# First experts' outputs added into two regions of token rows by the scatter itself

## The chip, the cores and the metric

One core of one Trainium2 chip runs the whole program in one launch. The metric is device time in microseconds (us) of one execution; the time before is the median of three runs. A profile of one further execution gives the durations that are read below. Engines: PE is TensorE (matrix multiply), PEld its weight loads, DVE is VectorE, ACT is ScalarE, POOL is GpSimd, SP is SyncE, which issues plain DMAs. GpSimd issues the indirect ones (scatters).

## The reference

The input `x` has 16 sequences of 128 tokens of 256 numbers (f32), 2048 tokens in all. Eight sublayers are added to it one after another, each times the tanh of a gate: attention, experts, attention, local attention layers, attention, experts, attention, a filter in the frequency domain. The change touches the second sublayer and what comes just before and after it:

```python
x = x + tanh(g_xattn[0]) * _L0_xattn_ref(_layernorm(x), ctx_1024, ctx_1024, mask, ...)
x = x + tanh(g_ffn[0])   * _L0_ffn_ref(_layernorm(x), gate_w, w1, w3, w2)
x = x + tanh(g_xattn[1]) * _L1_xattn_ref(_layernorm(x), ctx_1024, ctx_1024, W1, b1, W2, b2, gamma, beta)
...
# _L0_ffn_ref: 16 experts, each token goes to its 4 best
probs = softmax(x @ gate_w.T); topk_w, topk_idx = top_k(probs, 4); topk_w = topk_w / sum(topk_w)
expert_out = (silu(x @ w1[e]) * (x @ w3[e])) @ w2[e]
out[token] = sum over its 4 experts of topk_w * expert_out
```

## The kernel before

The program runs in phases, one after another, with a barrier between two of them. Within a phase each engine has its own list of instructions, written out in order by rounds (`each_round`: in round t a piece with offset o works on sequence t + o), and semaphores tie the engines together. An engine carries out its list in order: an instruction that waits holds up all that stand behind it on the same engine.

**L0x** (`heads_attention`) is the first attention; beside it the tokens are routed. For every two sequences VectorE picks the four best experts (`pick`), works out places (`places`), and in `shares` (lines 1310 to 1335) the weight of each expert for each token and, by a running count in four doubling steps, which of the token's four rows each expert's output is: the columns `D` to `D + E` of a row of `hr` hold weights, those from `D + E` on hold addresses of output rows. GpSimd then scatters each token's row of 288 numbers into the regions of its four experts in DRAM (`send`, line 419; 64 scatters of 128 rows). SyncE's list in L0x loads contexts, weights, and clears spare rows (`spare_rows`).

**L0f tiles** (`expert_tiles`) works through 79 tiles of 128 rows; all rows of a tile have one expert. Per tile SyncE loads the 128 rows (`xs`), TensorE transposes them, multiplies by `w1` and `w3` (`hidden`, line 3118), transposes the gated product and multiplies by `w2` (`down`, line 3140). ScalarE writes the weighted result to one of 12 buffers `ys` (`out`, line 3201). VectorE finds the output row of each of the 128 rows (`owned`, `paired`, `spotted`, lines 3321 to 3337), padding rows getting a row of their own per tile through `C_PAD`. GpSimd scatters `ys` to these rows of `outs` (line 3044): the tensor has one row for each of the 79 x 128 places of padding and then four for each token, so no two scatters write one row. A buffer of `ys` is used again 12 tiles later, after its scatter has landed (`r.s_out`). Ten of the 64 `send` scatters are still to do when the tiles begin; GpSimd does two behind each of the first five tile scatters. SyncE waits for all of them before it loads tile 24. The phase ends when GpSimd has seen every scatter land.

**L1x** (`single_attention`) goes over the 16 sequences. SyncE fetches the four rows of each of 128 tokens, 512 KB at a time, into one of three buffers `got` (`fetch`, line 458). From sequence 2 on GpSimd adds the second of the four to the first (`pairs`, line 2142), and TensorE adds the rest up by multiplying with the identity (`combine`, line 2169: four matmuls for the first two sequences, three afterwards). VectorE adds the sum to `X` and takes its statistics, GpSimd works out the inverse root (`root1`), ScalarE normalises (`hn`), and attention, a small MLP and two more normalisations follow (`root2` feeds ScalarE's `xn`, which TensorE turns in `turn_rows`; `root3` follows the output). The order within a round is, on TensorE: combine, turn_weights, turn_rows, turn_in, values, scores, hidden, output; on GpSimd: pairs, beta_rows, root1, root2, root3.

The second experts (L2f) use the same `expert_tiles` and `Route`, and stay as they are.

Of the kernel before, what the change touches and what calls it, by code (L numbers as in the profile page):

```python
# [21 lines left out]
P = 128  # L22
# [58 lines left out]
META = 2 * E  # L81
ROW = D + META

# [7 lines left out]
class Step:  # L91


    def __init__(self, n, parity, half):
        self.n, self.p, self.h = n, parity, half
# [290 lines left out]
class Route:  # L386


    def __init__(self, nc, ctx, sems, name, gate, which, unit, keep, ready=0):
# [16 lines left out]
        self.outs = nc.dram_tensor(f"outs_{name}", (TILES * P + NB * S * TOPK, D), F32).ap()  # L406
# [5 lines left out]
        self.s_empty, self.s_place = sem("emptied"), sem("place")  # L412

    def turned(self, n):
        n = n if self.keep else n % 2
        return self.xT[:, :, n * P:(n + 1) * P]

# [139 lines left out]
def heads_attention(nc, c, name, gate, mask=None, loads=(), route=None, gathered=None, store=None, given=None):  # L557
# [3 lines left out]
    with Phase(nc, name) as ph:  # L561
# [80 lines left out]
        def _(sp):  # L642
# [17 lines left out]

            def context_in(s):
                if s.n < G:
                    return
                after(sp, s_V, s.n - 1 - G)
                sp.dma_start(cT[:, s.p], c.dram["ctxT"][s.n]).then_inc(s_ctx[s.p], 16)
# [28 lines left out]
            if store is not None:  # L694
                c.dma(sp, "L3b", gbf[:, :], c.dram["row_L3f"].partition_broadcast(P))
            each_round([(mask_in, 6), (rows_in, 10)] * (mask is not None) + [(context_in, 3)] + [(get, 8)] * (gathered is not None)
                       + [(weights_in, 0)] + [(spare_rows, 0)] * (route is not None)
# [434 lines left out]
        def _(dve):  # L1132
# [34 lines left out]
            def bias_row(s):  # L1167
# [142 lines left out]
            def shares(s):  # L1310
# [10 lines left out]
                after(dve, r.s_sent[first % RING], 64 * (first // RING))  # L1321
                shared(nc.vector.tensor_tensor(w, ex[:, h, own], mark, ALU.mult), wait=False)
# [756 lines left out]
def single_attention(nc, c, gate, r, loads, given):  # L2079
# [4 lines left out]
    with Phase(nc, "L1x") as ph:  # L2084
        got, cT, cv = ph.sb("got", [P, 3, TOPK, D]), ph.sb("cT", [P, 3, KC, P]), ph.sb("cv", [P, 3, D])
# [14 lines left out]
         s_r2, s_xn, s_T2, s_x1, s_x1b, s_H, s_h1, s_o, s_st3, s_mv3, s_r3, s_t, s_out, s_pair) = ph.semaphores(  # L2100
            "gb g x st1 mv1 r1 hn xb T hT S mx exp pt pT v rs y st2 mv2 r2 xn T2 x1 x1b H h1 o st3 mv3 r3 t out pair")
        block = ph.block()
        LOW, HIGH = -4, NB + 4
        ALL_BY_PE = 2

        @block.sync
        def _(sp):
# [15 lines left out]
        def _(pool):  # L2123
# [825 lines left out]
def expert_tiles(nc, c, r, weights, glu, first, shared=False, loads=(), turned_next=False, behind=(), given=None):  # L2949
# [10 lines left out]
    with Phase(nc, r.name + "_tiles") as ph:  # L2960
# [76 lines left out]
        def _(pool):  # L3037
# [3 lines left out]
            for t in range(TILES):  # L3041
                pool.wait_ge(s_y, t + 1)
                pool.wait_ge(s_spot, t + 1)
                nc.gpsimd.indirect_dma_start(r.outs, bass.IndirectOffsetOnAxis(spot[:, t % YR:t % YR + 1], 0), ys[:, t % YR],  # L3044
                                             None).then_inc(r.s_out[t % YR], 16)
# [170 lines left out]
        def _(dve):  # L3216
# [117 lines left out]
            def spotted(t):  # L3334
                dve.wait_ge(s_pair, t + 1)
                after(dve, r.s_out[t % YR], 16 * (t // YR))
                nc.vector.tensor_tensor(spot[:, t % YR:t % YR + 1], pair[:, t % YR, 1:2], c.consts[:, C_PAD + t:C_PAD + t + 1], ALU.max).then_inc(s_spot, 1)  # L3337
# [57 lines left out]
def flamingo_stack(nc, dram, out):  # L3395
    with ExitStack() as ctx:
# [6 lines left out]
        with ExitStack() as first:  # L3403
            r = Route(nc, first, ctx, "L0f", 1, 0, UNIT_GLU, False, READY)
# [148 lines left out]
```

## Time and profile before

| | us |
|---|---|
| median of 3 runs | 1678.15 (1675.67 to 1680.81) |
| profiled execution | 1681.19 |
| its span (first to last instruction) | 1679.4 |

In the profiled execution L0x ends at about 213.5 us, the L0f tiles run from 214 to 358 us and L1x from 358.5 to about 460 us. The profile has views: busy time of each engine, groups of instructions by line with what ended the idle time before them, instructions in order of time, tables of stretches, and DMA issues with the time from issue to landing. In a row of the time view the columns are start, duration, engine, line, operation, output and inputs, and in brackets the engine's idle time just before and what ended it. "Issue" there means that the engine waited for nothing that the profile shows.

### The profile page before, as it was taken

The numbers are of one execution on the slowest core, as the hardware profiler recorded it, in microseconds if no ns is written. First come the engines' busy times: TensorE is split into PE (matmuls) and PEld (weight loads), VectorE is DVE, ScalarE is ACT, GpSimd is POOL, SyncE is SP. The second block draws the span as 40 slices with busy tenths as digits, with TensorE's granted clock in tenths as the row PEclk, the third lists the DMA queues.
The fourth block names the chain that finished last, engine by engine and source line by source line (L and its number), as shares of the span: only waits on it lengthen the run. The fifth ranks groups of instructions, "written<-read, shape, count | busy, mean of one in ns | idle before, by whom it ended". The sixth has DMA issues, their size and how long they took to land. (4 is left out here: it accounts for less than half of the span.)

```text
span 1679.4 us, 39434 instructions
## 1 busy us (share of the span) xinstructions
PE 1594.0 (95%) x12232; PEld 1275.1 (76%) x12245; DVE 1175.1 (70%) x3923; ACT 940.8 (56%) x2555; POOL 904.6 (54%) x1227
## 2 busy tenths in 40 slices
PE   6999889989889999999999999988998999989998
PEld 4777568867756777777787777767786888977886
DVE  4787766636757777777777777746887576646875
ACT  3677445537655666566665666527874244424453
POOL 2356576557655555554555545421477444457863
PEclk9999899999999999999999999999999999999999
DMA  4334177656134000000000000014443555542210
GB/s 146 104 111 120 66 231 223 180 198 226 52 111 156 4 5 4 6 4 5 4 4 6 5 4 4 6 52 136 155 171 107 176 142 151 148 144 91 65 43 27
DMA packets 83996, 150.84 MB, mean 90 GB/s; under 512 B 12208, under 2 KB 61584, under 8 KB 81616
## 3 DMA queue, kind: packets, MB, share of 16 engines
q1 hardware_dynamic: 70064, 108.71, 21.2%
q0 software_dynamic: 13728, 39.60, 6.5%
q8 instruction: 104, 1.70, 0.4%
q14 instruction: 100, 0.82, 0.2%
HBM read 90.12 MB, written 56.07 MB: 87 GB/s over the span
## 5 line engine op out<-in xcount | busy, mean ns | idle before, releaser
L2611 PE MATMUL L1f_psQ<-L1f_xT,arena 128*128 128x128 f32 x1408 | 174.0, 277 | 0.9 <-ACT L1f_xT L2689 0.9
L2478 POOL TENSOR_TENSOR L1f_pr<-L1f_pr,L1f_rs 128x512 f32<-128x512 f32 x64 | 66.6, 1040 | 200.2 <-DVE L1f_rs L2809 127.1
L2611 PEld LDWEIGHTS L1f_psQ<-L1f_xT,arena 128*128 128x128 f32 x1408 | 170.9, 193 | 4.5 <-ACT L1f_xT L2689 1.1
L2707 ACT ACTIVATE L1f_sg<-L1f_psQ,vec1f 128x128 f32<-128x128 f32 x192 | 63.4, 364 | 133.3 <-PE L1f_psQ L2611 133.2
L3044 POOL DMA_INDIRECT outs_L2f<-L2f_tiles_ys,L2f_tiles_spot x79 | 76.5, 968 | 96.2 <-DVE L2f_tiles_spot L3337 65.6
L2535 PE MATMUL L1f_psQ<-arena,L1f_hT 128*128 128x512 f32 x256 | 118.4, 605 | 0.6 <-ACT L1f_hT L2696 0.6
L2471 POOL TENSOR_TENSOR L1f_rn<-L1f_ss,L1f_root_c 128x8 f32<-128x8 f32 x64 | 104.5, 1641 | 11.2 <-DVE L1f_ss L2799 8.0
L2658 ACT ACTIVATE L1f_pr<-L1f_masked,L1f_mx 128x128 f32<-128x128 f32 x256 | 81.4, 390 | 42.9 <-DVE L1f_mx L2771 42.9
L2488 POOL TENSOR_TENSOR L1f_rot<-L1f_qn,L1f_sinT 128x256 f32<-128x256 f32 x128 | 104.4, 846 | 0.0
L1045 ACT ACTIVATE L0x_pr<-L0x_psS,L0x_nmx 128x128 f32<-128x128 f32 x256 | 75.6, 423 | 43.4 <-DVE L0x_nmx L1215 43.4
L3044 POOL DMA_INDIRECT outs_L0f<-L0f_tiles_ys,L0f_tiles_spot x79 | 75.9, 961 | 42.8 <-ACT L0f_tiles_ys L3205 34.1
L2848 DVE SCALAR_TENSOR_TENSOR L1f_hid<-L1f_psQ,vec1f,L1f_sg 128x128 f32<-128x128 f32 x192 | 61.2, 347 | 50.4 <-ACT L1f_sg L2707 49.8
L2622 PE MATMUL L1f_psB<-arena,L1f_hid 128*128 128x256 f32 x384 | 93.6, 380 | 0.0
L2535 PEld LDWEIGHTS L1f_psQ<-arena,L1f_hT 128*128 128x128 f32 x256 | 46.0, 189 | 52.0 <-issue 51.1
L3119 PE MATMUL L0f_tiles_psH<-arena,L0f_tiles_xT 128*128 x316 | 84.5, 391 | 0.6 <-issue 0.4
L1045 ACT ACTIVATE L2x_pr<-wide_L2f,L2x_nmx 128x128 f32<-128x128 f32 x256 | 74.7, 411 | 18.4 <-DVE L2x_nmx L1215 18.4
L3114 PE MATMUL wide_L2f<-L2f_tiles_xT,L2f_tiles_ws 128*128 128x128 f32 x632 | 84.0, 276 | 1.0 <-DVE L2f_tiles_xT L3313 0.6
L3141 PE MATMUL L2f_tiles_psY<-arena,L2f_tiles_aT 128*128 x316 | 81.1, 380 | 0.0
L3114 PEld LDWEIGHTS wide_L2f<-L2f_tiles_xT,L2f_tiles_ws 128*128 128x128 f32 x632 | 76.8, 192 | 2.4 <-issue 1.5
L423 POOL DMA_INDIRECT rows_L2f<-hr_L2f,place_L2f x64 | 64.8, 1012 | 19.5 <-issue 18.2
L444 POOL TENSOR_SCALAR var<-mv 128x1 f32<-128x1 f32 x80 | 18.5, 231 | 104.6 <-DVE mv L437 96.6
L423 POOL DMA_INDIRECT rows_L0f<-hr_L0f,place_L0f x64 | 63.6, 994 | 19.1 <-issue 16.2
(565 smaller groups left out, 4558.7 us busy)
## 6 DMA issues: line engine op xcount, KB each, us to landing
L0f_tiles_xs<-rows_L0f SPq DMA_DIRECT2D x79, 144.0 KB, 2.7
L2f_tiles_xs<-rows_L2f SPq DMA_DIRECT2D x79, 144.0 KB, 2.4
arena<-in_w_L2f SPq DMA_DIRECT2D x8, 1120.0 KB
arena<-in_w_L1f SPq DMA_DIRECT2D x8, 1088.0 KB, 7.2
L1x_got<-outs_L0f SPq DMA_DIRECT2D x16, 512.0 KB, 4.0
L3x_got<-outs_L2f SPq DMA_DIRECT2D x16, 512.0 KB, 3.7
arena<-in_w_L0f SPq DMA_DIRECT2D x8, 768.0 KB, 4.6
given_L2x<-hr_L0f SPq DMA_DIRECT2D x10, 512.0 KB, 3.0
```

What stands on the lines that cost most here:

```text
L423: nc.gpsimd.indirect_dma_start(r.rows, bass.IndirectOffsetOnAxis(r.place[:, n, j:j + 1], 0), r.hr[:, n % RING, :], None).then_inc(r.s_sent ...
L1045: ins = nc.scalar.activation(pr[:, s.p, g, j * P:(j + 1) * P], psS[:, g, j * P:(j + 1) * P], ACT.Exp, bias=nmx[:, s.p, 4 * g + j:4 * g + j ...
L2471: nc.gpsimd.tensor_tensor(rn[:, s.p, h], ss[:, s.p, h], root_c[:, 0:LH], ALU.pow).then_inc(s_rn, 1)
L2488: nc.gpsimd.tensor_tensor(to[:, w, i], of[:, w, o], sin, ALU.mult).then_inc(s_rot, 1)
L2535: mm = nc.tensor.matmul(out, hT[:, s.p, k], part(s, k * 3 * INNER + j * INNER, INNER), start=(k == 0), stop=(k == KC - 1))
L2611: mm = nc.tensor.matmul(out, w, xT[:, k], start=(k == 0), stop=(k == KC - 1), skip_group_check=True)
L2622: mm = nc.tensor.matmul(psB[:, 0:D], hid[:, u], part(s, UNITS_AT + u * UNIT_GLU + 2 * D, D), start=(u == 0), stop=(u == U - 1), skip_group ...
L2658: ins = nc.scalar.activation(pr[:, s.p, r, k * P:(k + 1) * P], masked[:, r, k], ACT.Exp, bias=mx[:, s.p, h:h + 1], scale=-1.0)
L3044: nc.gpsimd.indirect_dma_start(r.outs, bass.IndirectOffsetOnAxis(spot[:, t % YR:t % YR + 1], 0), ys[:, t % YR], None).then_inc(r.s_out[t % ...
L3114: mm = nc.tensor.matmul(psH[:, t % 2, m * P:(m + 1) * P], ws[:, t % 2, k * W + m * P:k * W + (m + 1) * P], xT[:, t % 2, k * P:(k + 1) * P] ...
L3119: mm = nc.tensor.matmul(psH[:, t % 2, 0:W], xT[:, t % 2, k * P:(k + 1) * P], c.arena[:, bass.ds(cols[t] + (first + k * W), W)], start=(k = ...
L3141: mm = nc.tensor.matmul(psY[:, t % 2, 0:D], aT[:, t % 2, i * P:(i + 1) * P], c.arena[:, bass.ds(cols[t] + (first + 2 * W + i * D), D)], st ...
```

## The change

`outs` of the first experts becomes two regions (`SUMS = 2`), each with 128 rows for padding and then one row a token (`SUMMED`). Tiles of even number scatter into the first region, those of odd number into the second, and the scatter adds to what is there (`compute_op=ALU.add`) in place of writing. Since two scatters that add to one region must not overlap in time, scatter t waits on GpSimd until scatter t - 2 has landed. Both regions are set to zero during L0x by 17 DMAs of 256 KB on SyncE's queue, and scatter 0 waits for these. `shares` needs no count of a token's experts any more: the address columns all hold the token's row. `spotted` takes the larger of that and the partition's number (the padding row), and adds the region's start. In L1x a fetch brings two rows a token (256 KB), the pair sum on GpSimd goes, and `combine` has two matmuls for every sequence.

```diff
+SUMMED = P + NB * S
+SUMS = 2
...
+def fetch_sums(sp, r, s, into, done):
+    rows = r.outs.rearrange("(i t) d -> t i d", i=SUMS)[P + s.n * S:P + (s.n + 1) * S]
+    sp.dma_start(into, rows).then_inc(done, 16)
...
+            def sums_cleared(s):
+                for i in [s.n] + [NB] * (s.n == NB - 1):
+                    row = i * 2 * P
+                    sp.dma_start(r.outs[row:row + 2 * P].rearrange("(i p) d -> p i d", i=2),
+                                 c.zero[:, 0:D].unsqueeze(1).broadcast_to([P, 2, D])).then_inc(r.s_cleared, 16)
...
-                       + [(weights_in, 0)] + [(spare_rows, 0)] * (route is not None)
+                       + [(weights_in, 0)] + [(spare_rows, 0)] * (route is not None) + [(sums_cleared, 0)] * (route is not None and route.summed)
...
+                    if r.summed:
+                        nc.vector.tensor_scalar(r.tokens[:, :], c.consts[:, C_TOKEN:C_TOKEN + NB], 1.0 / TOPK, float(P - TILES * P // TOPK),
+                                                ALU.mult, ALU.add)
...
+                if r.summed:
+                    shared(nc.vector.tensor_tensor(w, ex[:, h, own], mark, ALU.mult))
+                    shared(nc.vector.tensor_reduce(total[:, own], w, AXX, ALU.add))
+                    shared(nc.vector.reciprocal(total[:, own], total[:, own]))
+                    shared(nc.vector.scalar_tensor_tensor(r.hr[:, ring, D:D + E], w, c.gates[:, r.gate:r.gate + 1],
+                                                          total[:, own].unsqueeze(2).broadcast_to([P, size, E]), ALU.mult, ALU.mult),
+                           wait=False)
+                    nc.vector.tensor_copy(r.hr[:, ring, D + E:ROW], r.tokens[:, first:first + size].unsqueeze(2)
+                                          .broadcast_to([P, size, E])).then_inc(r.s_place, 1)
+                    return
...
-        got, cT, cv = ph.sb("got", [P, 3, TOPK, D]), ph.sb("cT", [P, 3, KC, P]), ph.sb("cv", [P, 3, D])
+        got, cT, cv = ph.sb("got", [P, 3, SUMS, D]), ph.sb("cT", [P, 3, KC, P]), ph.sb("cv", [P, 3, D])
...
-                fetch(sp, r, s, got[:, s.n % 3], s_got[s.n % 3])
+                fetch_sums(sp, r, s, got[:, s.n % 3], s_got[s.n % 3])
...
-            def pairs(s):
-                if s.n >= ALL_BY_PE:
-                    pool.wait_ge(s_got[s.n % 3], 16 * (s.n // 3) + 16)
-                    nc.gpsimd.tensor_tensor(got[:, s.n % 3, 0], got[:, s.n % 3, 0], got[:, s.n % 3, 1], ALU.add).then_inc(s_pair, 1)
...
-            each_round([(pairs, 3), (beta_rows, 1), (root1, 2), (root2, -1), (root3, -3)], LOW, HIGH)
+            each_round([(beta_rows, 1), (root1, 2), (root2, -1), (root3, -3)], LOW, HIGH)
...
-                after(pe, s_pair, s.n + 1 - ALL_BY_PE)
-                for j in range(TOPK):
-                    if j == 1 and s.n >= ALL_BY_PE:
-                        continue
-                    mm = nc.tensor.matmul(psG[:, 0:D], c.ident, got[:, s.n % 3, j], start=(j == 0), stop=(j == TOPK - 1))
+                for j in range(SUMS):
+                    mm = nc.tensor.matmul(psG[:, 0:D], c.ident, got[:, s.n % 3, j], start=(j == 0), stop=(j == SUMS - 1))
...
+                if r.summed:
+                    if t == 0:
+                        pool.wait_ge(r.s_cleared, 16 * (NB + 1))
+                    if t >= SUMS:
+                        pool.wait_ge(r.s_out[(t - SUMS) % YR], 16 * ((t - SUMS) // YR + 1))
+                    nc.gpsimd.indirect_dma_start(r.outs, bass.IndirectOffsetOnAxis(spot[:, t % YR:t % YR + 1], 0), ys[:, t % YR],
+                                                 None, compute_op=ALU.add).then_inc(r.s_out[t % YR], 16)
...
+                if r.summed:
+                    nc.vector.tensor_scalar(spot[:, t % YR:t % YR + 1], pair[:, t % YR, 1:2], c.consts[:, C_PART:C_PART + 1],
+                                            float(t % SUMS * SUMMED), ALU.max, ALU.add).then_inc(s_spot, 1)
```

## Rows read from the trace of the kernel before

**Rows 1.** The page's busy time of each engine: us, share, instructions.
```profile
PE 1594.0 (95%) x12232; PEld 1275.1 (76%) x12245; DVE 1175.1 (70%) x3923; ACT 940.8 (56%) x2555; POOL 904.6 (54%) x1227
```

**Rows 2.** Stretches: length, busy PE, PEld, DVE, ACT, POOL; clock, DMA share, GB/s.
```profile
80.00:186.00 106.00, 103.49 (x1058) 82.36 (x1056) 86.69 (x302) 74.22 (x251) 65.33 (x93) 1.00 0.35 110
...
277.00:356.00 79.00, 77.53 (x420) 65.92 (x420) 46.55 (x228) 43.44 (x141) 46.62 (x49) 1.00 0.58 171
390.00:440.00 50.00, 49.30 (x307) 41.63 (x306) 39.66 (x122) 36.17 (x112) 42.58 (x102) 1.00 0.53 173
```

**Rows 3.** Groups by line, 222 to 358 us: busy, mean ns; idle before, releasers.
```profile
L3044 POOL DMA_INDIRECT outs_L0f<-L0f_tiles_ys,L0f_tiles_spot x79 | 75.9, 961 | 42.8 <-ACT L0f_tiles_ys L3205 34.1 <-issue 4.6 <-DVE L0f_tiles_spot L3337 4.2
```

**Rows 4.** Order of time in the L0f tiles: tile 0, tiles 6 and 7, the last.
```profile
225.93 0.95 POOL L3044 DMA_INDIRECT outs_L0f<-L0f_tiles_ys,L0f_tiles_spot  x1 [1.09 <-ACT L0f_tiles_ys L3205]
...
246.13 0.96 POOL L3044 DMA_INDIRECT outs_L0f<-L0f_tiles_ys,L0f_tiles_spot  x1 [0.30 <-ACT L0f_tiles_ys L3205]
247.40 1.13 POOL L3044 DMA_INDIRECT outs_L0f<-L0f_tiles_ys,L0f_tiles_spot  x1 [0.30 <-issue]
...
354.48 0.47 ACT L3205 ACTIVATE L0f_tiles_ys<-L0f_tiles_psY,L0f_tiles_pair 128x256 f32<-128x256 f32 x1 [0.87 <-PE L0f_tiles_psY L3141]
355.23 0.96 POOL L3044 DMA_INDIRECT outs_L0f<-L0f_tiles_ys,L0f_tiles_spot  x1 [0.56 <-ACT L0f_tiles_ys L3205]
```

**Rows 5.** The view of tile `ys`: scatters' landings, all, then the last two.
```profile
DMA to landing us min/median/max: 2.4/3.1/5.3
...
DMA to landing us min/median/max: 2.4/2.4/2.4
```

**Rows 6.** DMA issues; then landings of `got` issued at 422.5, `cT` at 429.7.
```profile
L0f_tiles_xs<-rows_L0f SPq DMA_DIRECT2D x79, 144.0 KB, 2.7
...
DMA to landing us min/median/max: 3.6/3.6/3.6
...
DMA to landing us min/median/max: 2.1/2.1/2.1
```

**Rows 7.** TensorE in order of time, L1x: a steady round, then its drain.
```profile
410.21 1.46 PE L2176 MATMUL L1x_psG<-L1x_got,consts 128*128 128x256 f32 x6
...
411.73 0.44 PE L2213 MATMUL L1x_psX<-consts,L1x_xn 128*128 128x128 f32 x2
...
417.12 0.44 PE L2213 MATMUL L1x_psX<-consts,L1x_xn 128*128 128x128 f32 x2
...
443.55 0.44 PE L2213 MATMUL L1x_psX<-consts,L1x_xn 128*128 128x128 f32 x2 [0.80 <-ACT L1x_xn L2259]
...
448.17 0.44 PE L2213 MATMUL L1x_psX<-consts,L1x_xn 128*128 128x128 f32 x2 [0.50 <-ACT L1x_xn L2259]
```

**Rows 8.** GpSimd in order of time, the same round of L1x.
```profile
411.15 0.22 POOL L2131 TENSOR_SCALAR L1x_v<-L1x_mv 128x1 f32<-128x1 f32 x1
...
412.38 0.73 POOL L2145 TENSOR_TENSOR L1x_got<-L1x_got 128x256 f32<-128x256 f32 x1
413.06 0.73 POOL L2137 TENSOR_TENSOR X<-X,L1x_gb 128x256 f32<-128x256 f32 x1
...
416.17 0.26 POOL L2153 TENSOR_SCALAR L1x_n<-L1x_mv,L1x_r 128x1 f32<-128x1 f32 x1
```

**Rows 9.** TensorE in order of time, the opening of L1x.
```profile
358.56 2.96 PE L430 MATMUL L1x_psX<-causal,ident 128*128 128x512 bf16 x13 [1.10 <-PEq L175]
362.28 1.97 PE L2176 MATMUL L1x_psG<-L1x_got,consts 128*128 128x256 f32 x8 [0.75 <-DMA L1x_got<-outs_L0f]
```

**Rows 10.** VectorE in order of time, the last batch of `shares`, first and last.
```profile
211.82 0.19 DVE L1322 TENSOR_TENSOR L0x_weight<-L0x_ex,L0x_sel 128x32 f32<-128x32 f32 x1
...
213.28 0.19 DVE L1333 SCALAR_TENSOR_TENSOR hr_L0f<-L0x_count,consts 128x32 f32<-128x32 f32 x1
```

**Rows 11.** A stretch at the opening of the tiles (columns as in rows 2).
```profile
219.60:223.10 3.50, 3.47 (x9) 2.83 (x10) 1.03 (x7) 0.28 (x1) 2.59 (x4) 0.51 0.87 271
```

More of the change, by code:

```diff
@@ L386, with __init__ @@
 class Route:
-    def __init__(self, nc, ctx, sems, name, gate, which, unit, keep, ready=0):
+    def __init__(self, nc, ctx, sems, name, gate, which, unit, keep, ready=0, summed=False):
+        self.summed = summed
         self.name, self.gate, self.which, self.unit, self.keep, self.ready = name, gate, which, unit, keep, ready
@@ L405, in __init__ @@
         self.rows = nc.dram_tensor(f"rows_{name}", (E * REGION + SPARE * P, ROW), F32).ap()
-        self.outs = nc.dram_tensor(f"outs_{name}", (TILES * P + NB * S * TOPK, D), F32).ap()
+        self.outs = nc.dram_tensor(f"outs_{name}", (SUMS * SUMMED if summed else TILES * P + NB * S * TOPK, D), F32).ap()
         def sem(n):
@@ L412, in __init__ @@
         self.s_empty, self.s_place = sem("emptied"), sem("place")
+        if summed:
+            self.tokens = sb("tokens", [P, NB])
+            self.s_cleared = sem("cleared")
     def turned(self, n):
@@ L2099, in single_attention @@
         (s_gb, s_g, s_x, s_st1, s_mv1, s_r1, s_hn, s_xb, s_T, s_hT, s_S, s_mx, s_exp, s_pt, s_pT, s_v, s_rs, s_y, s_st2, s_mv2,
-         s_r2, s_xn, s_T2, s_x1, s_x1b, s_H, s_h1, s_o, s_st3, s_mv3, s_r3, s_t, s_out, s_pair) = ph.semaphores(
-            "gb g x st1 mv1 r1 hn xb T hT S mx exp pt pT v rs y st2 mv2 r2 xn T2 x1 x1b H h1 o st3 mv3 r3 t out pair")
+         s_r2, s_xn, s_T2, s_x1, s_x1b, s_H, s_h1, s_o, s_st3, s_mv3, s_r3, s_t, s_out) = ph.semaphores(
+            "gb g x st1 mv1 r1 hn xb T hT S mx exp pt pT v rs y st2 mv2 r2 xn T2 x1 x1b H h1 o st3 mv3 r3 t out")
         block = ph.block()
         LOW, HIGH = -4, NB + 4
-        ALL_BY_PE = 2
         @block.sync
@@ L3043, in _ @@
                 pool.wait_ge(s_spot, t + 1)
-                nc.gpsimd.indirect_dma_start(r.outs, bass.IndirectOffsetOnAxis(spot[:, t % YR:t % YR + 1], 0), ys[:, t % YR],
-                                             None).then_inc(r.s_out[t % YR], 16)
+                if r.summed:
[5 more added lines that the diff above has]
+                                                 None, compute_op=ALU.add).then_inc(r.s_out[t % YR], 16)
+                else:
+                    nc.gpsimd.indirect_dma_start(r.outs, bass.IndirectOffsetOnAxis(spot[:, t % YR:t % YR + 1], 0), ys[:, t % YR],
+                                                 None).then_inc(r.s_out[t % YR], 16)
                 if READ:
@@ L3336, in spotted @@
                 after(dve, r.s_out[t % YR], 16 * (t // YR))
-                nc.vector.tensor_tensor(spot[:, t % YR:t % YR + 1], pair[:, t % YR, 1:2], c.consts[:, C_PAD + t:C_PAD + t + 1], ALU.max).then_inc(s_spot, 1)
+                if r.summed:
+                    nc.vector.tensor_scalar(spot[:, t % YR:t % YR + 1], pair[:, t % YR, 1:2], c.consts[:, C_PART:C_PART + 1],
+                                            float(t % SUMS * SUMMED), ALU.max, ALU.add).then_inc(s_spot, 1)
+                else:
+                    nc.vector.tensor_tensor(spot[:, t % YR:t % YR + 1], pair[:, t % YR, 1:2], c.consts[:, C_PAD + t:C_PAD + t + 1],
+                                            ALU.max).then_inc(s_spot, 1)
             def weights_out(t):
@@ L3403, in flamingo_stack @@
         with ExitStack() as first:
-            r = Route(nc, first, ctx, "L0f", 1, 0, UNIT_GLU, False, READY)
+            r = Route(nc, first, ctx, "L0f", 1, 0, UNIT_GLU, False, READY, True)
             heads_attention(nc, c, "L0x", 0, mask=dram["mask"], loads=("L0f", "L1x"), route=r)
```

## Prediction

> **What bounds the kernel now.** I read the busy time first: TensorE is busy 95% of a span of 1679.4 us, GpSimd 54% [rows 1]. A change to GpSimd's scatters is therefore paid only where GpSimd becomes what others wait for, so I went by stages. In both stages that the change touches TensorE is busy at full clock: 77.53 of 79.00 us in the second half of the expert tiles, 49.30 of 50.00 in the middle of L1x [rows 2]. The groups of instructions of the tile stage then say what GpSimd does there: 79 scatters of 961 ns, with 42.8 us of idle time before them, most of it waiting for ScalarE's `ys`, that is for TensorE's tiles [rows 3]. The scatter is hidden now, with slack. What matters is how it is hidden: in the time order of GpSimd [rows 4] scatter follows scatter at as little as 1.27 us where tiles are waiting (246.13, 247.40), and nobody waits for a scatter to land until its buffer comes round 12 tiles later. The landings are 2.4, 3.1 and 5.3 us after issue (least, median, most), and 2.4 for the two at the very end [rows 5]. So several scatters are in flight at a time, and the latency costs nothing.
>
> **The new wait, the largest term.** Scatter t now waits on GpSimd for the landing of scatter t-2. Behind it in GpSimd's queue stand all later scatters (and, for the first five tiles, two sends a tile, which tile 24's load waits for); L1x waits for the last landing. The stage thus has two interleaved chains, and its pace is half of (landing + wake). The wake is 0.28 us: the last `ys` ends at 354.48 + 0.47 = 354.95 and its scatter starts at 355.23 [rows 4]. Up to tile 6 the sends keep the scatters apart (225.93 for tile 0, 246.13 for tile 6, 3.4 us a tile), so t-2 is some 6.7 us old and the wait is nothing. From tile 6 at 246.13 to tile 78 there are 72 tiles, 36 steps of a chain. With a landing of L the last scatter starts at 246.13 + 36 (L + 0.28), against 355.23 now; its own landing grows from 2.4 to L. The stage grows by 36 (L + 0.28) - 109.1 + (L - 2.4) = 37 L - 101.4. It is nothing while 36 (L + 0.28) is under 109.1, which is **L = 2.75 us**: from there the chain, and not TensorE, sets the end. The ring of 12 `ys` lets TensorE run ahead, but cannot hide this, as the end of the stage is the last scatter.
>
> What L will be no row shows, since nothing in this kernel adds as it scatters. The low end is the plain scatter in this stage, 3.1 (should the destination be read for nothing; below that only if the lighter traffic of a slower stage brings it to the 2.4 of the last two). The high end is a whole load ahead of a whole scatter: tile rows land 2.7 us after issue [rows 6], so 2.7 + 3.1 = 5.8. Between: the 128 KB that are read more. 512 KB of `got` land in 3.6 us and 128 KB of `cT` in 2.1 [rows 6], so 0.5 us per 128 KB; and GpSimd has a third access to describe for each row, so I add half of the 0.96 us that it spends on two [rows 3], 0.5. I take **L = 3.1 + 0.5 + 0.5 = 4.1**, which is nearer to the scatter's row than to the sum of load and scatter, because reading and writing of different rows need not take turns. The term is 37 x 4.1 - 101.4 = **+50.3 us**; the ends give 37 x 3.1 - 101.4 = +13.3 and 37 x 5.8 - 101.4 = +113.2.
>
> The rows show a scatter whose landing is mostly latency: 0.96 us of issue and 1.4 more for 128 KB [rows 4, 5]. The Trainium skill, page "DMA: Bandwidth & Descriptors", section "Rules for kernel authors", says that an accumulating DMA reads its destination and writes it later with nothing holding the bytes in between, so a second one on the same bytes has to wait for the first one's semaphore; that is the rule which speaks against this change, and no run here shows it yet. The same skill, page "Collectives: The Full Stack", section "The bandwidth ceiling: the fold count and why AG ≠ RS ≠ AR", says that the addition itself is free and only the second read costs, so that bytes moved take twice as long. By that alone L would be an estimated 3.1 + 0.5 = 3.6 and the term +31.8.
>
> **L1x gains.** A round at the steady state takes 5.39 us (TensorE's `psX` transposes at 411.73 and 417.12) [rows 7]. The combine falls from three matmuls (1.46 us in six records) to two, so by 0.49, and GpSimd's pair sum of 0.73 goes. Two loops run at this pace. TensorE alone: after 0.49 less it needs 4.90. The other goes over two rounds: from `psX` through TensorE's queue to the end of `output`, VectorE's statistics and GpSimd's root3, then pair sum, beta row, root1 and root2, ScalarE's `xn`, and `psX` two rounds on. GpSimd's part of it has almost no idle time, as the ends and starts of its row show [rows 8]. Two rounds of 5.39 lose about 0.7, so 5.04 a round. In the drain, with neither combine nor pair sum, the step is 4.62 (443.55 to 448.17) [rows 7], so 5.04 is no less than the machine can do. I take 0.35 us a round for 13 rounds, 4.5, and for the opening, where TensorE waits 0.75 us for a 512 KB fetch and then runs eight records of 1.97 us, for two sequences in turn [rows 9], 1.5 of at most 2.7. **L1x: -6.0**, between -3 (the loops hold) and -9 (0.49 x 14 and 2).
>
> **What is hidden, with its cover.** VectorE's `shares` falls from ten instructions to five: the last batch takes 211.82 to 213.47 now, before the barrier [rows 10]; five with three waits take about 1.2, so -0.4 there. In the other batches TensorE is busy 103.49 of 106.00 us and covers it [rows 2]; without that cover the gain is at most 8 x 0.25 = 2. The 17 clears are 4.5 MB on SP's queue ahead of the context loads, at about 0.35 us each to issue, in a stage whose transfers take 35% of the DMA engines [rows 2]; the loads run rounds ahead, so 0; if that fails, one load is late once, under 3 us. Scatter 0's wait for the clears is over long before 225.9. The new form of `spot` is one instruction for one: 0. SP's fetch is one issue as before: 0.
>
> **The clock.** TensorE will be done 12 tiles before the last scatter, 12 x 2.19 = 26 us of idle time. After short gaps in its work at the opening of the tile stage the granted clock was 0.51 for 3.5 us [rows 11]. The L1x opening then runs at the lower level of 1.2 GHz: its 2.96 us of spin [rows 9] become 5.9, past the fetch. I take +3, between 0 and +5.
>
> **Sum.** 50.3 - 6.0 - 0.4 + 3 = +46.9. The profiled execution took 1681.2 us (span 1679.4 and 1.8 around it), so 1728.1; it stands 3.0 above the median of 1678.15, so **1725 us**. The ends of this case: L = 3.1 gives 13.3 - 9 - 2.4 = +2, 1680; L = 5.8 gives 113.2 - 3 + 5 = +115, 1793.
>
> **Rivals.** (1) *The add lands in 2.75 us or less*: TensorE stays the bound of the tiles, only L1x's gain is left: -6.0 - 0.4, **1672 us**, faster (1667 to 1676 by the bounds). For it: late in the stage the two last landings were 2.4, and slower chains thin the traffic. Against it: the median of the plain scatter is already 3.1, and the add has a read on top. A landing of 2.8 to 3.0 gives no change that can be told (a measurement of this kernel tells 0.3%, 5 us). (2) *An engine cannot hold its eight rows* (128 rows on 16 engines), so that half of them read only after the others are read and written: 2.7 + 3.1 + 2.7 = 8.5, 37 x 8.5 - 101.4 = +213, less 3.4, **1885 us**. It decides from 5.8 on; nothing in the trace speaks for or against it. (3) *Descriptors, not landing*: if GpSimd's instruction doubles to 1.92 us, issue alone is 2.22 us a tile, 246.1 + 72 x 2.22 = 405.9, +50.7: about the forecast's time by another cause, told apart by the duration of the scatter's row. (4) The change does less than it says: two rows a token, but L1x's loops hold their pace. That is 6 more, 1731, within the forecast.
>
> **Chances.** The chain decides with L between 3.0 and 5.8: 69% (rival 3 is 10 of these). Rival 1: 12%. Landing 2.8 to 3.0: 8%. Rival 2 and anything over 5.8: 11%. So faster by over 0.3% 12%, within 0.3% 8%, slower 80%. The range reaches from rival 1's value to the upper bound of the forecast, 1671 to 1793; it leaves out rival 2 and half of rival 1. Without rival 1 the likeliest case's own range is 1680 to 1793.
>
> **What would show it.** GpSimd's idle time before the scatters should be ended by landings and no longer by ScalarE's `ys`; scatters should come at about 2.2 us from tile 6 on, with a landing near 4.1; TensorE's share of the tile stage should fall to some 75%, with ScalarE's `ys` waiting for `out` semaphores; L1x rounds should be near 5.0. If the scatters keep their 1.6 us, the landing is under 2.75 and the forecast is wrong at its first step. If GpSimd's instruction is much over 0.96 us, rival 3. If rounds of L1x stay at 5.4, the second loop was misread.

## The result, and the profile after

| | before, us | after, us |
|---|---|---|
| median (5 runs each) | 1680.54 (1675.67 to 1680.88) | 1749.33 (1744.86 to 1753.06) |
| ratio, 95% interval | | 1.042 (1.040 to 1.043) |
| profiled execution | 1681.19 | 1751.53 |
| its span | 1679.4 | 1749.6 |

The change costs 69 us by the medians; the forecast was +47 (1725, range 1671 to 1793). By the spans it is 70.2, and four moments of the two profiles say where it lies. The starts are those of GpSimd's scatters, SyncE's first fetch of L1x and VectorE's last add of `psG` to `X`.

| us from the start of the span | before | after | difference grows by |
|---|---|---|---|
| scatter of tile 0 | 225.93 | 221.84 | -4.1 |
| scatter of tile 6 | 246.13 | 246.69 | +4.7 |
| scatter of tile 78, the last | 355.23 | 424.50 | +68.7 |
| first fetch of L1x | 358.53 | 429.05 | +1.3 |
| last add of L1x | 438.59 | 508.44 | -0.7 |
| end | 1679.4 | 1749.6 | +0.3 |

So nearly the whole loss lies in the 72 tiles from tile 6 on, and L1x gives next to nothing back. First the busy time of each engine on the page of after, which answers to [rows 1], and then the table of stretches (columns as in rows 2: length, busy time of PE, PEld, DVE, ACT and POOL, granted clock, DMA share, GB/s).

```profile
PE 1608.5 (92%) x12209; PEld 1266.5 (72%) x12209; DVE 1168.6 (67%) x3884; ACT 942.1 (54%) x2555; POOL 944.7 (54%) x1213
```

```profile
80.00:186.00 106.00, 103.73 (x1059) 82.62 (x1059) 85.92 (x276) 74.77 (x253) 63.74 (x91) 1.00 0.44 138
246.70:424.50 177.80, 127.08 (x570) 88.79 (x568) 60.23 (x314) 60.84 (x189) 112.33 (x72) 0.94 0.67 113
345.00:424.00 79.00, 48.47 (x207) 32.15 (x204) 20.59 (x110) 21.74 (x68) 51.18 (x33) 0.87 0.58 86
409.60:433.50 23.90, 4.42 (x11) 1.61 (x12) 0.00 (x0) 1.49 (x2) 13.21 (x10) 0.50 0.48 77
440.30:447.10 6.80, 5.87 (x19) 3.97 (x20) 1.96 (x7) 2.59 (x7) 3.79 (x9) 0.50 0.85 283
470.00:520.00 50.00, 46.87 (x298) 39.14 (x297) 39.15 (x123) 38.11 (x118) 37.88 (x94) 1.00 0.34 101
```

The first line is L0x, where the clears went: its DMA share rose from 0.35 to 0.44 and TensorE is as busy as in [rows 2]. From tile 6 to the last scatter TensorE is busy for 127 of 178 us; in the last 79 us of it for 48.47, where the last 79 us of before had 77.53 [rows 2]. GpSimd is not full either, 112 of 178 us. Neither engine paces the stage; something between them does. The group of the scatters, to be set beside [rows 3] (line, engine, operation, tiles, count; then busy us and mean ns; then idle time ahead of them with what ended it):

```profile
L3071 POOL DMA_INDIRECT outs_L0f<-L0f_tiles_ys,L0f_tiles_spot x79 | 123.7, 1565 | 67.8 <-ACT L0f_tiles_ys L3235 29.2 <-DVE L0f_tiles_spot L3368 23.0 <-issue 10.2
```

The instruction itself grew from 961 to 1565 ns. The names behind the idle time mislead here: `ys` and `spot` of a tile were written, from tile 20 on, some 22 to 26 us before its scatter starts (TensorE runs about 10 tiles ahead). Only the end of the order of time, where nothing else is left to blame, names the landing. GpSimd in order of time, as in [rows 4] (start, duration, engine, line, operation, tiles, and in brackets the idle time before and what ended it):

```profile
244.77 1.61 POOL L3071 DMA_INDIRECT outs_L0f<-L0f_tiles_ys,L0f_tiles_spot  x1 [0.30 <-issue]
246.69 1.65 POOL L3071 DMA_INDIRECT outs_L0f<-L0f_tiles_ys,L0f_tiles_spot  x1 [0.31 <-issue]
...
387.15 1.56 POOL L3071 DMA_INDIRECT outs_L0f<-L0f_tiles_ys,L0f_tiles_spot  x1 [0.30 <-issue]
389.76 1.56 POOL L3071 DMA_INDIRECT outs_L0f<-L0f_tiles_ys,L0f_tiles_spot  x1 [1.05 <-ACT L0f_tiles_ys L3235]
391.75 1.56 POOL L3071 DMA_INDIRECT outs_L0f<-L0f_tiles_ys,L0f_tiles_spot  x1 [0.43 <-DVE L0f_tiles_spot L3368]
...
418.12 1.56 POOL L3071 DMA_INDIRECT outs_L0f<-L0f_tiles_ys,L0f_tiles_spot  x1 [0.99 <-DMA outs_L0f<-L0f_tiles_ys,L0f_tiles_spot]
420.12 1.56 POOL L3071 DMA_INDIRECT outs_L0f<-L0f_tiles_ys,L0f_tiles_spot  x1 [0.44 <-issue]
422.55 1.56 POOL L3071 DMA_INDIRECT outs_L0f<-L0f_tiles_ys,L0f_tiles_spot  x1 [0.87 <-DMA outs_L0f<-L0f_tiles_ys,L0f_tiles_spot]
424.50 1.56 POOL L3071 DMA_INDIRECT outs_L0f<-L0f_tiles_ys,L0f_tiles_spot  x1 [0.40 <-issue]
```

And the landings by the view of tile `ys` (all of them, beside [rows 5]; then the one issued at 387.15 alone; then the one issued at 420.12):

```profile
DMA to landing us min/median/max: 3.5/3.9/5.3
...
DMA to landing us min/median/max: 3.8/3.8/3.8
...
DMA to landing us min/median/max: 3.6/3.6/3.6
```

The trace holds the landings of 72 of the 79 scatters here, and of only 19 before the change, so the medians of 3.9 and 3.1 rest on unequal samples.

The scatter issued at 420.12 landed at 423.7, and the scatter two after it began at 424.50, about 0.8 us later. This time from the landing to the start of the scatter that waits for it is called the wake here. In the trace's unrounded times the least wake is 0.76 us from tile 6 on (67 scatters t for which the landing of t - 2 is recorded). 40 of the 67 begin within 0.8, and 19 others begin 0.30 us after the scatter before them ended. The last 8 begin 0.86 to 1.38 us after the landing, later than either moment gives. So, but for these 8, scatter t starts at the later of two moments: landing of t - 2 plus 0.76, or end of t - 1 plus 0.30. Two tiles take (424.50 - 246.69) / 36 = 4.94 us.

L1x on TensorE, beside [rows 7] and [rows 9]: the spin at its opening, the first two combines, then four steady rounds and the drain.

```profile
429.08 5.12 PE L442 MATMUL L1x_psX<-causal,ident 128*128 128x512 bf16 x13 [22.13 <-PEq L177]
434.04 1.03 PE L2198 MATMUL L1x_psG<-L1x_got,consts 128*128 128x256 f32 x4
435.75 1.10 PE L2198 MATMUL L1x_psG<-L1x_got,consts 128*128 128x256 f32 x4 [0.69 <-DVE X L2324]
...
482.81 0.44 PE L2235 MATMUL L1x_psX<-consts,L1x_xn 128*128 128x128 f32 x2
488.15 0.44 PE L2235 MATMUL L1x_psX<-consts,L1x_xn 128*128 128x128 f32 x2 [0.35 <-ACT L1x_xn L2281]
493.06 0.44 PE L2235 MATMUL L1x_psX<-consts,L1x_xn 128*128 128x128 f32 x2
498.38 0.44 PE L2235 MATMUL L1x_psX<-consts,L1x_xn 128*128 128x128 f32 x2 [0.33 <-ACT L1x_xn L2281]
...
513.54 0.44 PE L2235 MATMUL L1x_psX<-consts,L1x_xn 128*128 128x128 f32 x2 [0.80 <-ACT L1x_xn L2281]
518.16 0.44 PE L2235 MATMUL L1x_psX<-consts,L1x_xn 128*128 128x128 f32 x2 [0.50 <-ACT L1x_xn L2281]
```

Steady rounds alternate between 4.91 and 5.33 us, 5.12 on average, where they took 5.38. But the spin at the opening takes 5.12 us in place of 2.96, for the granted clock is 0.50 (of 2.4 GHz, so 1.2) from 409.6 to 433.5 and again from 440.3 to 447.1.

### The profile page after: what moved, and what is told of

It reads as the page before. It is cut to its first block and busy times, and to the rows that moved or that the text cites. A ratio compares the mean times of both kernels' runs of the same rounds, so it can differ in the third digit from the quotient of the medians.

```text
span 1749.6 us, 39339 instructions
## 1 busy us (share of the span) xinstructions
PE 1608.5 (92%) x12209; PEld 1266.5 (72%) x12209; DVE 1168.6 (67%) x3884; ACT 942.1 (54%) x2555; POOL 944.7 (54%) x1213
## 3 DMA queue, kind: packets, MB, share of 16 engines
HBM read 85.93 MB, written 60.52 MB: 84 GB/s over the span
## 5 line engine op out<-in xcount | busy, mean ns | idle before, releaser
L3071 POOL DMA_INDIRECT outs_L0f<-L0f_tiles_ys,L0f_tiles_spot x79 | 123.7, 1565 | 67.8 <-ACT L0f_tiles_ys L3235 29.2
L3074 POOL DMA_INDIRECT outs_L2f<-L2f_tiles_ys,L2f_tiles_spot x79 | 76.5, 969 | 96.4 <-DVE L2f_tiles_spot L3371 65.9
L3149 PE MATMUL L0f_tiles_psH<-arena,L0f_tiles_xT 128*128 x316 | 88.0, 402 | 13.4 <-issue 11.5
L3144 PEld LDWEIGHTS wide_L2f<-L2f_tiles_xT,L2f_tiles_ws 128*128 128x128 f32 x632 | 76.9, 192 | 3.2 <-DVE L2f_tiles_ws L3382 1.9
L3368 DVE TENSOR_SCALAR L0f_tiles_spot<-L0f_tiles_pair,consts 128x1 uint32<-128x1 f32 x79 | 16.7, 212 | 93.1 <-DMA outs_L0f<-L0f_tiles_ys,L0f_tiles_spot 93.1
L3149 PEld LDWEIGHTS L0f_tiles_psH<-arena,L0f_tiles_xT 128*128 128x128 f32 x316 | 54.5, 192 | 30.5 <-issue 26.1
L435 POOL DMA_INDIRECT rows_L2f<-hr_L2f,place_L2f x64 | 64.8, 1012 | 19.3 <-issue 18.7
```

Source lines behind the costliest of these rows:

```text
L3144: mm = nc.tensor.matmul(psH[:, t % 2, m * P:(m + 1) * P], ws[:, t % 2, k * W + m * P:k * W + (m + 1) * P], xT[:, t % 2, k * P:(k + 1) * P] ...
L3149: mm = nc.tensor.matmul(psH[:, t % 2, 0:W], xT[:, t % 2, k * P:(k + 1) * P], c.arena[:, bass.ds(cols[t] + (first + k * W), W)], start=(k = ...
```

## The experiments

Two theories stood at the start. **Theory A** is the forecast's, with the sizes that the trace of after gives: the pace is set by the chain of waits, (landing + wake) / regions, above a floor by GpSimd's issue of 1.56 + 0.30 = 1.87 us a tile. The **rival** is that the add as such costs (traffic, or the length of the instruction) and the wait only fills time that would be lost anyway. The kernel before was run again beside the experiments: the median is 1680.65 us beside three regions, plain writes with the waits kept, two of four rows and the spin, and 1678.77 beside the other three (13 runs each).

**Three regions.** One chain more, so that each wait is for a scatter three tiles back; everything else stays, adds included.

```diff
-SUMS = 2
+SUMS = 3
...
-                    row = i * 2 * P
+                    row = i * SUMS * P
...
```

> The changed kernel with three regions in place of two (scatter t waits for t - 3; three rows a token are cleared, fetched and added up by three matmuls). Theory A, the chain of waits: a scatter starts 0.76 us after scatter t - 2 has landed, which takes 3.9 us, so two tiles take 4.7 to 4.9. With three regions the chain allows 4.66 / 3 = 1.55 us a tile, and GpSimd's own instruction (1.56 + 0.30 = 1.87 us) becomes the pace: the last scatter at about 247 + 72 x 1.87 = 382 us in place of 424.5, some 1709 us in all with 3 us given back in L1x. Theory B, the traffic or the descriptors of the add set the pace and the wait is only where it shows: the spacing stays near 2.45 us and the time near 1749.

1711.32 us (1711.06 to 1713.04), ratio 1.018 (1.016 to 1.021). GpSimd's last three scatters in order of time:

```profile
380.47 1.56 POOL L3071 DMA_INDIRECT outs_L0f<-L0f_tiles_ys,L0f_tiles_spot  x1 [0.30 <-DMA outs_L0f<-L0f_tiles_ys,L0f_tiles_spot]
382.33 1.56 POOL L3071 DMA_INDIRECT outs_L0f<-L0f_tiles_ys,L0f_tiles_spot  x1 [0.30 <-issue]
384.20 1.56 POOL L3071 DMA_INDIRECT outs_L0f<-L0f_tiles_ys,L0f_tiles_spot  x1 [0.30 <-issue]
```

Landings by the view of tile `ys`:

```profile
DMA to landing us min/median/max: 3.7/4.4/5.8
```

Most scatters now follow one another at 0.30 us (60 of the last 73), that is at 1.87 a tile, although they land later (4.4) than with two regions; the mean from tile 6 on is 1.92. So without the wait for t - 2 the last scatter comes about 40 us earlier (424.50 - 384.20), and what is left is GpSimd's own pace: 1.87 us a tile against some 1.62 of TensorE. These 0.25 us make 18 over 72 tiles; the rest is mainly that before the change scatter 6 started 10.4 us after its `ys` was written and GpSimd caught up by tile 30, while now it stays some 14 to 17 us behind.

**Plain writes with the waits kept.** Two regions, no add. The run shows what waiting alone costs.

```diff
-                                                 None, compute_op=ALU.add).then_inc(r.s_out[t % YR], 16)
+                                                 None).then_inc(r.s_out[t % YR], 16)
```

> The changed kernel with all its waits, but its scatters write and don't add (the sums of the first experts are left out: of the rows that meet in a region the last one stays). Theory A: the landing is that of the plain scatter, 3.1 us, and GpSimd's instruction 0.96, but the chain of two regions stays: (3.1 + 0.76) / 2 = 1.93 us a tile, last scatter at about 247 + 36 x 3.86 = 386, some 1709 us. Theory B, it is the add alone that costs: tiles at TensorE's 1.64 us, last scatter near 355 and a time of about 1675, below the kernel before.

1704.11 us (1700.56 to 1708.17), ratio 1.013 (1.010 to 1.016). Group of the scatters:

```profile
L3071 POOL DMA_INDIRECT outs_L0f<-L0f_tiles_ys,L0f_tiles_spot x79 | 75.7, 959 | 71.9 <-DVE L0f_tiles_spot L3368 31.2 <-DMA outs_L0f<-L0f_tiles_ys,L0f_tiles_spot 20.7 <-ACT L0f_tiles_ys L3235 13.1
```

The last scatters in order of time:

```profile
378.40 0.96 POOL L3071 DMA_INDIRECT outs_L0f<-L0f_tiles_ys,L0f_tiles_spot  x1 [0.33 <-issue]
380.28 0.96 POOL L3071 DMA_INDIRECT outs_L0f<-L0f_tiles_ys,L0f_tiles_spot  x1 [0.92 <-DMA outs_L0f<-L0f_tiles_ys,L0f_tiles_spot]
381.56 0.96 POOL L3071 DMA_INDIRECT outs_L0f<-L0f_tiles_ys,L0f_tiles_spot  x1 [0.32 <-issue]
```

Landings by the view of tile `ys`:

```profile
DMA to landing us min/median/max: 2.4/2.7/4.8
```

The instruction is back at 0.96 us and the landing at 2.7, and still the last scatter comes at 381.56, 26 us later than before. Even an add that cost nothing at all would have lost by the wait.

**Three regions, plain writes.** Neither a long instruction nor a wait that binds: the first experiment without its add.

```diff
-SUMS = 2
+SUMS = 3
...
-                                                 None, compute_op=ALU.add).then_inc(r.s_out[t % YR], 16)
+                                                 None).then_inc(r.s_out[t % YR], 16)
```

> The kernel with three regions, but with plain writes in place of adds; the wait for the scatter three before stays. It leaves out the sums over a token's experts. Theory: with plain writes the landing is 2.7 and the instruction 0.96 us, so three interleaved chains pace (2.7 + 0.76) / 3 = 1.15 us a tile and the issue 0.96 + 0.30 = 1.26, both under TensorE's 1.62; the last scatter starts near 355 as before the change, and the total is 1676 to 1682. The 30 us by which the adding kernel with three regions is slower are then the longer instruction of the add alone. Rival (waiting for landings costs as such, or clears, routing and L1x have a part in it): 1695 to 1711.

1675.14 us (1671.41 to 1677.42), ratio 0.997 (0.995 to 0.999). Group of the scatters:

```profile
L3071 POOL DMA_INDIRECT outs_L0f<-L0f_tiles_ys,L0f_tiles_spot x79 | 76.3, 966 | 42.5 <-ACT L0f_tiles_ys L3235 21.0 <-DMA outs_L0f<-L0f_tiles_ys,L0f_tiles_spot 9.4 <-DVE L0f_tiles_spot L3368 7.3
```

The last two in order of time:

```profile
351.15 0.96 POOL L3071 DMA_INDIRECT outs_L0f<-L0f_tiles_ys,L0f_tiles_spot  x1 [0.55 <-ACT L0f_tiles_ys L3235]
352.66 0.96 POOL L3071 DMA_INDIRECT outs_L0f<-L0f_tiles_ys,L0f_tiles_spot  x1 [0.55 <-ACT L0f_tiles_ys L3235]
```

TensorE's tiles release the scatters again, and the stage is as long as before the change. Clears, routing, the new `spot` and the new fetch thus cost nothing that shows, even at the size for three regions. With the two runs above and the change itself this makes a square (start of the last scatter, us):

| | wait hardly binds (three regions) | wait for t - 2 (two regions) |
|---|---|---|
| plain write, 0.96 us | 352.66 | 381.56 (+28.9) |
| add, 1.56 us | 384.20 (+31.5) | 424.50 (+71.8) |

Each alone costs about 30 us, and both together 11 more than their sum. The add also lands later (3.9 against 2.7 in the median, 4.0 against 3.0 in the mean of those recorded from tile 6 on), and that counts only where landings are waited for: by the means 36 x 1.0 = 36 of the 43 us between the two kernels with two regions. Taking away the wait (40 us) or the add (43 us) is thus worth about the same.

**One region.** The chain made as tight as it can be.

```diff
-SUMS = 2
+SUMS = 1
...
```

> The changed kernel with one region in place of two: every scatter waits for the landing of the one before it, the clears are 17 of 128 KB, and L1x fetches one row a token. Chain theory: one chain instead of two, so the pace is the whole of landing plus wake. In the changed kernel the wake after a landing was 0.76 us and the landing 3.9 (median), so 4.66 to 4.9 us a tile; tile 6 at about 250, the last scatter at 250 + 72 x 4.66 to 4.9 = 585 to 603. From the last scatter to the end of the span were 1325 us in the changed kernel; L1x with one row less gains some 3: 1910 to 1930. Rival (the adding traffic or the GpSimd instruction sets the pace, not the wait): both are the same in this kernel, about 1750.

1917.16 us (two runs, 1911.81 and 1922.5), ratio 1.140 (1.134 to 1.146). The last scatters in order of time:

```profile
578.29 1.56 POOL L3071 DMA_INDIRECT outs_L0f<-L0f_tiles_ys,L0f_tiles_spot  x1 [2.88 <-DMA outs_L0f<-L0f_tiles_ys,L0f_tiles_spot]
582.90 1.56 POOL L3071 DMA_INDIRECT outs_L0f<-L0f_tiles_ys,L0f_tiles_spot  x1 [3.05 <-DMA outs_L0f<-L0f_tiles_ys,L0f_tiles_spot]
587.49 1.56 POOL L3071 DMA_INDIRECT outs_L0f<-L0f_tiles_ys,L0f_tiles_spot  x1 [3.03 <-DMA outs_L0f<-L0f_tiles_ys,L0f_tiles_spot]
```

Landings by the view of tile `ys`:

```profile
DMA to landing us min/median/max: 3.6/3.8/5.1
```

Tile 6 starts at 252.43, so 72 tiles take 335.1 us, 4.65 each: 3.8 + 0.76 = 4.56 and a little for the slower landings. The rival gave 1750. The rule of the chain holds for one and two regions, and for three the floor by issue takes over, as the rule says.

**Half of each row.** As many rows a scatter, half the bytes.

```diff
-(SUMS * SUMMED if summed else TILES * P + NB * S * TOPK, D)
+(2 * SUMS * SUMMED if summed else TILES * P + NB * S * TOPK, D // 2 if summed else D)
...
-                    nc.gpsimd.indirect_dma_start(r.outs, bass.IndirectOffsetOnAxis(spot[:, t % YR:t % YR + 1], 0), ys[:, t % YR],
+                    nc.gpsimd.indirect_dma_start(r.outs, bass.IndirectOffsetOnAxis(spot[:, t % YR:t % YR + 1], 0), ys[:, t % YR, 0:D // 2],
...
```

> The changed kernel with two regions, but each scatter adds only the first 128 of a row's 256 columns (the regions lie as half rows; it leaves out the sums of columns 128 to 255, which stay zero). The number of rows a scatter is the same and the bytes are half. Theory R (an add costs by the row): the instruction stays at 1.56 us and the landing at 3.7 to 3.9, so the total is 1740 to 1750. Theory B (it costs by the byte): the instruction falls to 0.96 to 1.26 us, the landing to about 3.3, a pair of tiles takes about 4.2 instead of 4.94, the last scatter comes 36 x 0.7 = 25 us earlier: 1720 to 1727.

1733.56 us (1730.53 to 1736.85), ratio 1.030 (1.027 to 1.034): between the two theories. Group of the scatters:

```profile
L3071 POOL DMA_INDIRECT outs_L0f<-L0f_tiles_ys,L0f_tiles_spot x79 | 123.5, 1563 | 55.1 <-ACT L0f_tiles_ys L3235 22.6 <-DVE L0f_tiles_spot L3368 18.4 <-issue 13.0
```

Landings by the view of tile `ys`:

```profile
DMA to landing us min/median/max: 3.2/3.6/5.7
```

GpSimd's instruction does not change, so it does not go by bytes, as theory R has it (no run changes the number of rows); the landing falls by 0.3 us, so a part of it goes by bytes. A pair of tiles takes 4.59 us in place of 4.94, and 36 x 0.35 = 12.6 of the 16 us follow from that.

**Two of four rows, in the kernel before.** L1x alone: the scatters stay as they were, L1x fetches two of a token's four rows, has no pair sum and two matmuls.

```diff
-                fetch(sp, r, s, got[:, s.n % 3], s_got[s.n % 3])
+                rows = r.outs[TILES * P + s.n * S * TOPK:TILES * P + (s.n + 1) * S * TOPK].rearrange("(t i j) d -> t i j d", i=2, j=2)
+                sp.dma_start(got[:, s.n % 3], rows[:, :, 0]).then_inc(s_got[s.n % 3], 16)
...
-            each_round([(pairs, 3), (beta_rows, 1), (root1, 2), (root2, -1), (root3, -3)], LOW, HIGH)
+            each_round([(beta_rows, 1), (root1, 2), (root2, -1), (root3, -3)], LOW, HIGH)
...
-                for j in range(TOPK):
-                    if j == 1 and s.n >= ALL_BY_PE:
-                        continue
+                for j in range(2):
...
```

> The kernel before with its plain scatter of four rows a token and no waits, of which L1x fetches two (two runs of 1 KB a token), sums two by two matmuls and has no pair sum (half of each token's sum is left out). It measures L1x's part of the change alone. Theory A: rounds of 5.12 us for 5.39 and a shorter opening at full clock: 13 x 0.27 + 1.5 = 5 us less than before, 1675. Rival: the loops of L1x hold and it is 1680, as the kernel before.

1677.14 us (1674.84 to 1682.75, 10 runs), ratio 0.999 (0.997 to 1.000). From the first fetch (356.53) to the last add to `X` (433.44) are 76.9 us, where before has 438.59 - 358.53 = 80.1. What L1x has to win is about 3 us, at the edge of what can be told, whatever the scatters do. The prize of the whole change was that small. Its opening was not all at full clock either: the granted clock was 0.50 from 364.6 to 371.4, where the kernel before had 1.00. The kernel with three regions and plain writes, which has three matmuls and no pair sum, had 1.00 throughout L1x and took 77.1 us for the same stretch (355.97 to 433.07).

**Spin to the end of the tiles.** TensorE kept at work while it has no tiles, so that L1x opens at full clock.

```diff
-            spin(nc, c, psT[:, 0], 14)
+            spin(nc, c, psT[:, 0], 110 if READ else 14)
```

> The changed kernel with 110 in place of 14 spin matmuls on TensorE at the end of the tile stage, so that it is busy while GpSimd's last scatters run (about 25 us of idle time in the changed kernel, after which L1x opens at the clock's lower level until 433.5 us and again from 440.3 to 447.1). Theory A: the opening of L1x is then at the full clock, 3 to 6 us less, about 1745. Rival: the opening waits for its fetches and GpSimd's chain and not for TensorE's clock: 1749, no change.

1751.5 us (1750.71 to 1752.14), ratio 1.042 (1.039 to 1.045): no gain over the changed kernel's 1749.33. TensorE in order of time:

```profile
400.71 25.84 PE L442 MATMUL L0f_tiles_psT<-causal,ident 128*128 128x512 bf16 x107 [0.22 <-issue]
428.77 4.65 PE L442 MATMUL L1x_psX<-causal,ident 128*128 128x512 bf16 x13 [2.23 <-PEq L177]
```

Stretches of the same run (columns as in rows 2):

```profile
405.10:428.80 23.70, 21.37 (x99) 9.55 (x100) 0.00 (x0) 0.07 (x1) 14.03 (x9) 1.00 0.52 55
428.90:432.40 3.50, 3.50 (x10) 1.18 (x8) 0.00 (x0) 1.32 (x2) 1.10 (x2) 0.51 0.62 203
```

The spin did hold the clock at 1.00 from 405.1 up to the end of the stage. But TensorE stood idle for the last 2.23 us of it, and the opening of L1x got 0.51 all the same, and 0.50 again from 439.2 to 446.0; from first fetch to last add it took 78.7 us instead of 79.4. The lower clock in L1x was thus shortened by about 1 us of 11. So this run doesn't measure the price of the lower clock; it shows that the spin did not buy it back.

## Why the prediction came out as it did

**What bounds the kernel, and the new wait.** The mechanism is as forecast: two interleaved chains through the landings, with the end of the stage at the last scatter. The start of the last scatter with one, two and three regions shows it (587.49, 424.50 and 384.20). The sign and the range held. The forecast was 23 us short against the span's 70.2, and 20 of these lie in the chain's term: +50.3 forecast, 70.5 measured up to the first fetch of L1x (429.05 against 358.53).

**The step that failed is the size of the wake**: "The wake is 0.28 us", read at a scatter that ScalarE had released [rows 4]. After a landing GpSimd's scatter starts 0.76 us later at the least (0.77 with plain writes, so this is not the add's). With that the predicted start of the last scatter, 246.13 + 36 x 4.38 = 403.8, becomes 403.8 + 36 x 0.48 = 421.1; it was 424.50. The error also moved the threshold: by the forecast an add that lands within 2.75 us is free, while with the right wake it is 109.1 / 36 - 0.76 = 2.27, below the fastest scatter in any row (2.4). With the right wake, rival 1 and the 20% left for "faster" and "same" have little ground; the plain writes with waits, landing at 2.7, show it: their last scatter comes 26 us later than before.

**The landing** was put at 4.1 and is 3.9 in the median, 4.0 in the mean of the recorded ones from tile 6 on: right, and nearer to the plain scatter than to load plus scatter, as argued. Of its two added terms, the 0.5 us for GpSimd stands against 0.60 by which the instruction grew (0.96 to 1.56, unchanged by half the bytes); that this is the describing of accesses is argued, not shown. Half the bytes took 0.3 off, against 0.5 that I had put in for all of the second read. What is left of the gap, 424.50 - 421.1 = 3.4 us, is small: tile 6 came 0.56 later, the mean landing was 0.09 shorter (-3.2), and scatters start later than landing plus wake, by 4.94 - 4.77 = 0.17 a pair (+6). Most of that (0.15) falls on scatters that began 0.30 us after the one before them: the chains hold each other up, as GpSimd serves them in order.

**Rival 3** named a cause that is there, but not as the one that decides: the instruction grew, by 0.6 and not by 0.96, to 1.87 us a tile with its gap. As a pace of its own it is hidden under the chain's 2.47; three regions bring it out, and it is then the loss of that kernel. I had set it beside the forecast as an alternative, while the landing is counted from the instruction's start, so that its growth is inside the chain as well. **Rival 2** (a landing of 8.5 us) did not come, as none is over 5.3; its time is also added up wrongly, since 1678.15 + 213 - 3.4 is 1888 and not 1885. **Rival 4**, that L1x's loops hold their pace, came in part, as said below.

The Trainium skill, page "Collectives: The Full Stack", section "The bandwidth ceiling: the fold count and why AG ≠ RS ≠ AR", by which in a reduction around a ring the addition is free and the second read costs, gave an estimated +31.8 through the landing. Here the square puts 31.5 us on the add where the wait hardly binds, but by GpSimd's instruction, which half the bytes left as it was, so the likeness of the two numbers is chance. The profile does not show the second read itself: the pages of the change and of plain writes with the same waits both have 85.93 MB of HBM read. The Trainium skill, page "DMA: Bandwidth & Descriptors", section "Rules for kernel authors", says that an accumulating DMA must wait for the earlier one's semaphore. The change obeys it, and this wait is worth about 40 of the 70 us; no run here adds without it.

**L1x.** Forecast -6.0, and +3 for the clock; measured -0.7 from first fetch to last add, both together. The steady rounds fell by 0.26 (by pairs) to 0.29 each and not 0.35 (37.65 to 35.64 us over the last 7 of the 15 steps between adds), and only these 7 run at it; I had counted 13. These 7 give -2.0. The earlier ones (6.98 among them, the same before and after) are not at this pace, and what sets them is open. The opening lost 0.3 up to the first add and 1.0 in the next eight steps. The two loops were also misread: with three regions, where a round has three matmuls as before and only the pair sum is gone, the last nine steps are 5.12 us each, no more than the average with two matmuls. So the matmul that is saved gives nothing in the steady rounds, and the gain there comes with the pair sum's going. That TensorE had 49.30 of 50.00 us busy [rows 2] did not mean that its work set the round. In the kernel before with two rows the stretch from first fetch to last add shrank by 3.2 us; so some 2.5 us were given back here. The lower clock at the very opening is the visible difference (spin 5.12 in place of 2.96, forecast 5.9); the second stretch at 0.50, from 440.3, is not, as the kernel before with two rows has one as long. The price of the lower clock was not measured by itself.

**The rest.** Tile 0's scatter came 4.1 us earlier than in the profile of before, where I had -0.4 for `shares`. The kernel before with two rows has the old `shares` and started at 223.01, so most of this lies between executions; about 1 us is left for the change, and it is not settled. The first six tiles took 24.85 us in place of 20.20 (six instructions 0.65 longer make 3.9 of it), which I had put at nothing: the sends were to cover the wait, which they did, but not the longer instruction. Both kernels with plain writes, waits and all, need 20.2 and 20.3 us for them. That the earlier start and these slower tiles nearly cancel is luck. The landing of the last scatter added 1.3 where 1.7 was forecast. Clears and fetch cost nothing, as forecast (three regions with plain writes). The tell-tales: spacing 2.47 a tile for the 2.2 forecast; TensorE's share 127 / 178 = 71% for 75%; the wait for buffers fell mostly on VectorE's `spot` and not on ScalarE's `ys`. The page's names for what ended GpSimd's idle time did not say "landing" in most cases, as I had expected them to; the starts set against the landings did.

No run here that adds beats the kernel before: adding needs 1.87 us a tile on GpSimd against TensorE's 1.62 even where the wait hardly binds, and L1x has only about 3 us to give.

## What to carry to other kernels

Before making one DMA wait for another's landing, divide (landing + wake) by the number of chains and set that against the present pace; take the wake from a row where a landing, not an engine, releases that same engine. Then look at the issuing instruction by itself, since a second bound can stand just behind the first one. And price the prize first with the gaining half alone: here two rows instead of four were worth about 3 us.

## What the runs showed of the hardware

- **The same landing wakes GpSimd's scatter much later than VectorE.** The scatter issued at 387.15 landed 3.8 us later, at 390.99 unrounded. VectorE's `spot`, waiting for that landing, starts at 391.09 (below); GpSimd's scatter, waiting for it too, at 391.75 (above): 0.10 and 0.76 us. It is 0.10 for all 55 `spot`s from tile 18 on whose landing is recorded, and never under 0.75 for GpSimd's scatters that wait for one, adding or plain. After ScalarE's `ys` the same instruction starts in 0.28 us [rows 4]; why a landing takes longer is open. VectorE in order of time, kernel after:

```profile
391.09 0.21 DVE L3368 TENSOR_SCALAR L0f_tiles_spot<-L0f_tiles_pair,consts 128x1 uint32<-128x1 f32 x1 [1.04 <-DMA outs_L0f<-L0f_tiles_ys,L0f_tiles_spot]
```

- **An adding scatter takes GpSimd 1.56 us in place of 0.96 for 128 rows, whether a row has 1 KB or 512 bytes.** The pages' queue 0, GpSimd's, shows the same bytes before and after, in more packets (columns: packets, MB, share of 16 engines' span). Before:

```profile
q0 software_dynamic: 13728, 39.60, 6.5%
```

After:

```profile
q0 software_dynamic: 21312, 39.60, 9.4%
```

7584 more packets over 79 scatters are 96 a scatter: 128 of 1 KB, one for each row, in place of 32 of 4 KB. The pages agree: beside plain writes with the same waits the change has 10113 more packets under 2 KB and 2528 fewer from 2 to 8 KB. The Trainium skill, page "Perfetto Trace Analysis", section "DMA Instruction — SWDGE (GPSIMD)", says that the profiler's end of such an instruction is when the last descriptor is written, not when the data has moved; an instruction that is as long for half the bytes agrees with that.
- **The clock fell after a short gap.** In the run with the long spin the granted clock was 1.00 for 23.7 us, the last 2.23 of them with TensorE idle, and 0.51 (the level of 1.2 GHz) for the 3.5 us that followed. In the run with three regions and plain writes the gap was 1.11 us, and the 6 us from 356 on had 1.00.
